# The second layer's bias: from a product on TensorE to a copy by VectorE into the output's bank

### What does this kernel compute?

```python
logits = tokens @ router_w.T
probs = softmax(logits)
rw, re = top_k(probs, 2)
rw = rw / max(rw.sum(-1), 1e-12)
combine = zeros(N, E).at[arange(N), re].set(rw)
out = tokens
for e in range(8):
    h = gelu(tokens @ w1[e] + b1[e])
    y = h @ w2[e] + b2[e]
    out = out + combine[:, e] * y
```

### What does the change do?

The table of the second bias, `b2wide`, now holds every expert's bias in f32 on all 128 partitions, written by one broadcasting DMA into the space of the attention's `qp_all` once that is no longer needed. The three parts and the work that made them are gone. VectorE copies the chunk's row of the table into `y_ps[c % 2]` (`put_bias`), behind the weighted sum that last read that bank, and both products of the second layer accumulate onto it. Each of the two banks is opened once by a product of zeros. The signal that a chunk's weights are ready is now given by the weights' copy itself.

```diff
@@ -106,6 +106,8 @@
 
         r = Region("region_q", NT * 2 * TP)
         qp_all = r.take(P, NT * 2 * TP).rearrange("p (t n) -> p t n", t=NT)
+        r.restart()
+        b2wide = r.take(P, NX * D).rearrange("p (e d) -> p e d", e=NX)
 
         r = Region("region_a", GT * (KW + P) + 2 * NT * P + 2)
         koh = r.take(P, 2 * GT * KW, BF16).rearrange("p (s c n) -> p s c n", s=2, c=GT)
...
@@ -380,10 +376,6 @@
                     sp.dma_start(w_all[:, :, at:at + D], a[name].rearrange("e (k p) f -> k p e f", p=P)[k]
                                  ).then_inc(w_in, 16)
             sp.dma_start(w_all[:, :, 4 * D:WROW], a["b1T"].rearrange("p (e k) -> p e k", e=NX)).then_inc(w_in, 16)
-            sp.wait_ge(b2_step, 5)
-            sp.wait_ge(rows_set, 3)
-            for s in range(3):
-                sp.dma_start(b2all[s:s + 1, :, :].rearrange("a e d -> a (e d)"), b2part[:, s, :]).then_inc(b2_done, 16)
 
             sp.wait_ge(xn_done, NT)
             sp.wait_ge(ctx_used, NT)
@@ -396,6 +388,10 @@
                     r2, e = divmod(t - 2, NX)
                     to, w = ((xs, ROW), (xs_next, WIDE))[r2]
                     sp.dma_start(to[e * CAP:e * CAP + P, :], null[:, 0:w]).then_inc(nulls_stored, 16)
+
+            sp.wait_ge(qn_done, NT)
+            sp.dma_start(b2wide.rearrange("p e d -> p (e d)"),
+                         a["b2"].rearrange("(a e) d -> a (e d)", a=1).to_broadcast([P, NX * D])).then_inc(b2_in, 16)
 
             def load_chunk(c):
                 at = sp.value_load(row_of[0:1, c:c + 1], min_val=0, max_val=RR - P)
@@ -504,15 +499,6 @@
                         nc.gpsimd.indirect_dma_start(
                             win[:, b, :], None, codes,
                             bass.IndirectOffsetOnAxis(start_i[:, b:b + 1], 0)).then_inc(wins_landed[b], 16)
-                if t == 2:
-                    pool.wait_ge(b2_in, 16)
-                    nc.gpsimd.tensor_copy(b2part[:, 0, :], b2own[:]).then_inc(b2_step, 1)
-                    for s in range(2):
-                        pool.wait_ge(b2_step, 2 * s + 1)
-                        nc.gpsimd.tensor_tensor(b2left[:], b2left[:] if s else b2own[:], b2part[:, s, :], ALU.subtract
-                                                ).then_inc(b2_step, 1)
-                        pool.wait_ge(b2_step, 2 * s + 2)
-                        nc.gpsimd.tensor_copy(b2part[:, s + 1, :], b2left[:]).then_inc(b2_step, 1)
                 if t % J == J - 1 and t // J >= 1:
                     split_z(t // J - 1)
             pool.wait_ge(qp_done, NT)
@@ -1153,15 +1139,23 @@
                                     ).then_inc(table_done, 1)
             dve.wait_ge(table_done, 1)
             dve.wait_ge(w_in, 80)
-            dve.wait_ge(b2_done, 48)
+            dve.wait_ge(b2_in, 16)
+            dve.wait_ge(y_open, 1)
+            expert_of = {}
 
             def copy_weights(c):
                 e = dve.value_load(expert_i[0:1, c:c + 1], min_val=0, max_val=NX - 1)
+                expert_of[c] = e
                 if c >= 3:
                     dve.wait_ge(y_ready, c - 2)
-                nc.vector.tensor_copy(wc[:, c % 3, :].rearrange("p (a f) -> p a f", a=1), w_all[:, bass.ds(e, 1), :])
-                nc.vector.tensor_copy(b2c[:, c % 3, :].rearrange("p (a f) -> p a f", a=1), b2all[:, bass.ds(e, 1), :]
+                nc.vector.tensor_copy(wc[:, c % 3, :].rearrange("p (a f) -> p a f", a=1), w_all[:, bass.ds(e, 1), :]
                                       ).then_inc(w_copied, 1)
+
+            def put_bias(c):
+                if c >= 2:
+                    dve.wait_ge(ys_done, c - 1)
+                nc.vector.tensor_copy(y_ps[c % 2][:, 0:D].rearrange("p (a f) -> p a f", a=1),
+                                      b2wide[:, bass.ds(expert_of[c], 1), :]).then_inc(b2_put, 1)
 
             def weigh_rows(c):
                 s = c % XB
@@ -1174,12 +1168,16 @@
                                                xch[:, s, PART:WIDE], ALU.mult, ALU.add).then_inc(ys_done, 1)
 
             copy_weights(0)
+            put_bias(0)
             copy_weights(1)
+            put_bias(1)
             for c in range(NCH):
                 if c + 2 < NCH:
                     copy_weights(c + 2)
                 dve.wait_ge(xch_in[c % XB], (c // XB + 1) * 16)
                 weigh_rows(c)
+                if c + 2 < NCH:
+                    put_bias(c + 2)
 
         @block.tensor
         def _(pe):
@@ -1514,17 +1512,18 @@
 
             def second_layer(c):
                 pe.wait_ge(gelu_done, c + 1)
-                if c >= 2:
-                    pe.wait_ge(ys_done, c - 1)
-                nc.tensor.matmul(y_ps[c % 2][:, 0:D], ones16[:], b2c[:, c % 3, :], start=True, stop=False)
+                pe.wait_ge(b2_put, c + 1)
                 for f in range(2):
                     last = nc.tensor.matmul(y_ps[c % 2][:, 0:D], hT[:, c % 2, f * P:(f + 1) * P],
-                                            wc[:, c % 3, (2 + f) * D:(3 + f) * D], start=False, stop=(f == 1))
+                                            wc[:, c % 3, (2 + f) * D:(3 + f) * D], start=False, stop=(f == 1),
+                                            skip_group_check=True)
                 last.then_inc(y_ready, 1)
 
             pe.wait_ge(pos_read, NR)
             pe.wait_ge(x2_done, NT)
             pe.wait_ge(tkT_done, copies_to(NR))
+            zero(y_ps[0][:, 0:D], True)
+            zero(y_ps[1][:, 0:D], True).then_inc(y_open, 1)
             pe.wait_ge(table_done, 1)
             keep_clock(m0, 20)
             turn_rows(0)
```

More of the change, by code:

```diff
@@ L170, in build @@
         wc = r.take(P, 3 * WROW).rearrange("p (s f) -> p s f", s=3)
-        b2c = r.take(P, 3 * D, BF16).rearrange("p (s f) -> p s f", s=3)
         dst = sb("dst", [TP, EC], I32)
@@ L182, in build @@
         rw = sb("rw", [P, 2, NX])
-        b2all = sb("b2all", [P, NX, D], BF16)
         bp = sb("bp", [TP, D])
@@ L204, in build @@
         null = sb("null", [P, WIDE])
-        b2own = sb("b2own", [P, NX * D // P])
-        b2left = sb("b2left", [P, NX * D // P])
-        b2part = sb("b2part", [P, 3, NX * D // P], BF16)
         e_diff = sb("e_diff", [1, NX, NX])
@@ L297, in build @@
         h1_done, h1_dve, g2_ready, h2_act, h2_dve = map(sem, ("h1_done", "h1_dve", "g2_ready", "h2_act", "h2_dve"))
-        w_in, b2_in, b2_step, b2_done, rows_set, null_set, nulls_stored = map(sem, (
-            "w_in", "b2_in", "b2_step", "b2_done", "rows_set", "null_set", "nulls_stored"))
+        w_in, b2_in, b2_put, y_open, rows_set, null_set, nulls_stored = map(sem, (
+            "w_in", "b2_in", "b2_put", "y_open", "rows_set", "null_set", "nulls_stored"))
         g3_ready, x2_done, stats2_done, var2_done, std2_done, shift2_done, tk_done = map(sem, (
@@ L362, in _ @@
                 sp.dma_start(w3g[q * H2:(q + 1) * H2, :], a["W3T"]).then_inc(gnn_in, 16)
-            sp.dma_start(b2own[:], a["b2"].rearrange("e (q f) -> (e q) f", f=NX * D // P)).then_inc(b2_in, 16)
             sp.dma_start(bp[:], a["bp"].rearrange("(a d) -> a d", a=1).to_broadcast([TP, D])).then_inc(mix_in, 16)
@@ L431, in _ @@
             nc.gpsimd.memset(null[:, D:ROW], NOWHERE).then_inc(null_set, 1)
-            nc.gpsimd.memset(b2all[:], 0.0).then_inc(rows_set, 1)
             nc.gpsimd.memset(rows[0:TP, :, D:ROW], 0.0).then_inc(rows_set, 1)
@@ L455, in set_tables @@
             def set_tables():
-                pool.wait_ge(rows_set, 3)
+                pool.wait_ge(rows_set, 2)
                 nc.gpsimd.affine_select(out=before[:], in_=before[:], compare_op=ALU.is_gt, fill=0.0, base=0,
@@ L471, in set_tables @@
                                allow_small_or_imprecise_dtypes=True).then_inc(rows_set, 1)
-                pool.wait_ge(rows_set, 4)
+                pool.wait_ge(rows_set, 3)
                 nc.gpsimd.tensor_copy(rows[0:TP, :, D], token_of[:]).then_inc(rows_set, 1)
@@ L1104, in _ @@
             dve.wait_ge(cum_done, 1)
-            dve.wait_ge(rows_set, 6)
+            dve.wait_ge(rows_set, 5)
             add_graph(0)
```

### What does the profiler show before the change?

The page is one execution under the profiler, slowest core; times in us unless marked ns, Lnnn a source line. Parts: engine busy times, 40 slices in busy tenths (PEclk is TensorE's granted clock), DMA queues, the critical chain, the costliest instruction groups (busy, mean ns, idle before and its releaser), DMA issues.

```text
span 478.5 us, 9994 instructions
## 1 busy us (share of the span) xinstructions
PE 429.0 (90%) x3238; PEld 320.3 (67%) x3247; DVE 319.2 (67%) x902; ACT 281.4 (59%) x624; POOL 175.6 (37%) x236
## 2 busy tenths in 40 slices
PE   1899999989999999999998987954999999999990
PEld 1687787766566666556555555641899999899990
DVE  3587959857777777777742798667366666666660
ACT  1757455756776777777772586640676776444440
POOL 5056685564111111011110014454244544445442
PEclk9999999999999999999999989785999999999996
DMA  8827111946788879887775001122356555566740
GB/s 214 183 75 230 34 27 49 308 81 122 125 153 151 161 173 182 183 160 156 110 131 111 1 24 59 56 79 83 109 189 187 190 184 159 157 165 188 188 134 0
DMA packets 111457, 63.02 MB, mean 132 GB/s; under 512 B 87754, under 2 KB 101971, under 8 KB 111407
## 3 DMA queue, kind: packets, MB, share of 16 engines
q1 hardware_dynamic: 104222, 47.11, 44.5%
q0 software_dynamic: 6368, 14.44, 8.7%
q10 hardware_dynamic: 816, 0.85, 0.7%
HBM read 22.96 MB, written 21.44 MB: 93 GB/s over the span
## 4 chain that ended last, share of the span: by engine, by line
PE 74%; DVE 7%; ACT 6%; DMA 5%; issue 2%; POOL 2%; another core or an unknown queue 1%; SPq 0%; POOLq 0%; DVEq 0%; ACTq 0%
PE bank L1299 12%; PE bank L1510 12%; PE bank L1521 11%; PE bank L1250 9%; PE bank L1217 5%; PE bank L1330 4%; PE bank L1226 4%; PE bank L1499 3%; PE bank L1193 3%; DMA region_a<-region_a 3%; PE bank L1233 2%; DMA rows<-in_x 2%; PE bank L1310 2%; ACT rows L675 1%; PE bank L1519 1%
## 5 line engine op out<-in xcount | busy, mean ns | idle before, releaser
L633 ACT CAST region_a<-bank 128x500 bf16<-128x500 f32 (+1 forms) x175 | 112.1, 668 | 46.1 <-PE bank L1250 41.9
L1299 PE MATMUL bank<-region_a,region_z 125*64 125x500 bf16 (+1 forms) x525 | 69.8, 361 | 2.5 <-DMA region_a<-region_a 2.5
L1250 PEld LDWEIGHTS bank<-region_a 128*128 128x128 bf16 x625 | 41.2, 101 | 42.6 <-issue 31.0
L1510 PE MATMUL bank<-region_a,region_c 128*128 128x128 f32 x496 | 65.9, 275 | 0.8 <-ACT region_a L709 0.8
L1250 PE MATMUL bank<-region_a 128*128 128x125 bf16 x625 | 64.8, 220 | 1.7 <-ACT region_a L633 1.4
L1521 PE MATMUL bank<-region_c,region_a 128*128 128x256 f32 x248 | 63.7, 379 | 0.0
L1510 PEld LDWEIGHTS bank<-region_a,region_c 128*128 128x128 f32 x496 | 60.2, 191 | 1.7 <-ACT region_a L709 1.3
L717 ACT ACTIVATE region_a<-bank,region_c 128x128 f32<-128x128 f32 x124 | 39.0, 366 | 34.0 <-PE bank L1510 34.0
L528 POOL COPY wide<-den 125x256 f32<-125x256 f32 x25 | 12.9, 516 | 119.4 <-DVE den L940 119.4
L1162 DVE COPY region_c<-region_w 128x1026 f32 x62 | 43.5, 701 | 16.2 <-issue 15.3
L569 POOL DMA_INDIRECT xs_next<-region_a x31 | 31.8, 1027 | 43.8 <-DVE region_a L1173 40.2
(11 more groups left out here) (228 smaller groups left out, 757.0 us busy)
## 6 DMA issues: line engine op xcount, KB each, us to landing
region_a<-xs_next SPq DMA_DIRECT2D x31, 259.0 KB
region_w<-in_w SPq DMA_DIRECT2D x4, 1024.0 KB, 9.6
region_a<-xs SPq DMA_DIRECT2D x31, 131.0 KB
rows<-in_x SPq DMA_DIRECT2D x5, 560.0 KB
xs_next<-null SPq DMA_DIRECT2D x8, 259.0 KB
xs_next<-null SPq DMA_DIRECT2D x1, 1554.0 KB
xs<-null SPq DMA_DIRECT2D x8, 131.0 KB
xs<-null SPq DMA_DIRECT2D x1, 786.0 KB
```

What stands on the lines that cost most here:

```text
L633: nc.scalar.copy(to, count_bank(n)[:, 0:w * TP].rearrange("p (c t u) -> p c t u", c=w, t=NT)).then_inc(adj_done, 1)
L1250: last = nc.tensor.matmul(count_bank(n)[:, (c - lo) * TP:(c - lo + 1) * TP], loh[:, t % 2, c, :], koh[:, t % 2, c, 0:TP], start=True, stop ...
L1299: last = nc.tensor.matmul(block_out(b), zparts[:, t, part, :], adjT[0:TP, t % 2, lo:hi, 0:TP], start=False, stop=False, skip_group_check=True)
L1510: last = nc.tensor.matmul(hid_ps[c % 2][:, f * P:(f + 1) * P], wc[:, c % 3, k * D + f * P:k * D + (f + 1) * P], xT[:, c % 2, k * P:(k + 1) ...
```

### How long did it take before?

| what | value |
|---|---|
| median of 3 runs | 479.07 us (478.78 to 480.69) |
| the profiled execution | 480.46 us, its span 478.5 us |
| PE busy (matmul) | 429.0 us, 90% |
| DVE busy | 319.2 us, 67% |
| ACT busy | 281.4 us, 59% |
| POOL busy | 175.6 us, 37% |
| chain that ended last | PE 74%, DVE 7%, ACT 6%, DMA 5% |
| 350 to 400 us: PE, DVE, ACT busy | 50.00, 32.87, 35.64 us |
| granted clock 350 to 450 us | 1.00 |

### Faster or slower?

The kernel now needs 2.9% more time.

| | before | after |
|---|---|---|
| median | 480.49 us (477.88 to 486.21, 10 runs) | 493.8 us (491.25 to 496.05, 10 runs) |
| span of the profiled execution | 478.5 us | 492.0 us |
| PE busy | 429.0 us | 437.1 us |
| DVE busy | 319.2 us | 333.3 us |
| first to last weighted sum (starts) | 340.60 to 467.78, 127.2 us | 341.05 to 481.29, 140.2 us |

The ratio after to before is 1.0288, with a 95% interval of 1.0261 to 1.0316: the changed kernel is slower by 2.9%, 13.3 us by the medians. The stage of the experts is 13.0 us longer, and it starts within half a microsecond of the same time; so the loss lies there, between one chunk and the next. (The forecast started from 479.07 us, the median of three runs; that of ten is 480.49.)

The account below looks back on a forecast made before the run. The prediction took TensorE's order in the expert stage, 2.09 us a chunk, as the bound: 479.1 us less 6.8 for the bias product plus 1.0 for new TensorE waits gives 473.3 us, range 471.3 to 477.8.

Parts of the forecast that it names:

- The bias copy itself and its wait: VectorE, each chunk of the expert stage: copy into the bank 0.35 us, plus some 0.05 us waiting on the weighted sum.
- the gap ahead of the weights' copy: VectorE, each chunk: idle time before the weights' copy, 0.25 us in the rows used, longer before some copies.
- The bias product is on TensorE's path: Expert stage, TensorE: removing the bias product saves 0.11 us a chunk, 62 times, 6.8 us.
- VectorE should stay just off the path: Expert stage: of VectorE's 0.59 us wait, the change takes 0.26 us net, the shorter period 0.11 us; 0.2 us stay.
- the spare time: VectorE's wait for TensorE's products in the expert stage: 0.59 us a chunk, from 30.7 us over 52.
- It is close: Expert stage: weights' copy starts about 0.4 us later, so TensorE waits where the gap ahead is longer; 1 us lost.
- The strongest way to slower: VectorE's round sets the period: 0.47 us bias copy, two 0.25 us gaps, 2.29 us a chunk, 491.5 us; slower chance 0.07.
- the other end of the estimate: VectorE's bias copy was put at 0.35 us, between a 0.22 us bf16 copy and a 0.47 us scaled sum.
- The setup's smaller work and the load of the wide table: Ahead of the expert stage: less setup work and a 1 MB table load should not move the kernel's end.

### Why was the prediction wrong?

The main cause: with the bias copy behind the weighted sum, VectorE needs 2.30 us a chunk, TensorE only 1.98 us, and so VectorE's round set the period of most of the 62 chunks, where TensorE's had been 2.08 us. The bias copy itself and its wait took 0.57 us where 0.40 was foreseen. Not foreseen at all is what happened to the gap ahead of the weights' copy, in which VectorE's sequencer reads the next expert's number into a register: that gap grew from 0.26 to 0.54 us, because the read could no longer run beneath the weighted sum (0.08 us) and because the read itself became longer (0.2 us, its own cause open). With that read moved one chunk ahead, and every copy kept, the kernel took 477.3 us in the place of 493.8. With the read left where it was and the bias copied ahead of the weighted sum, behind the weights' copy, it took 476.4 us.

Point by point:

- "The bias product is on TensorE's path, 0.11 us a chunk, 6.8 us in all." Right in kind. With the product alone left out of the kernel before, the time fell by 1.1% (0.4 to 1.7%), and a typical chunk took 1.98 us in the place of 2.09. Over the whole kernel about 4 to 5 us came, with an interval of 1.8 to 8.4.
- "VectorE should stay just off the path, 0.2 us stay." This is the step that failed. The forecast came to 1.50 + 0.26 = 1.76 us of VectorE's time a chunk, and the measured round is 105 / 45 = 2.33 us in the stretch of 345 to 450 us. Four terms were too small:
  - the gap ahead of the weights' copy was taken as it was, 0.26 us; it is 0.54 us (+0.28);
  - the spare time was read as a mean, 30.7 us over 52 casts, 0.59 us. But 7.22 us of the 30.7 stand ahead of the first chunk's cast, where the stage begins; the other 51 waited 23.5 us, 0.46 us each (+0.13);
  - the bias copy's wait on the sum ahead of it was put at 0.05 us and took 0.14 us (+0.09);
  - the copy was put at 0.35 us and took 0.43 us (+0.08).

  The two kinds of wait ahead of the cast, in the timeline of the kernel before:

```profile
340.53 0.15 DVE L1170 CAST region_a<-region_a 128x1 int32<-128x1 f32 x1 [7.22 <-PE bank L1521]
...
342.62 0.15 DVE L1170 CAST region_a<-region_a 128x1 int32<-128x1 f32 x1 [0.46 <-PE bank L1521]
```

  Together 0.58 us, and 1.76 + 0.58 = 2.34 us. The first is the largest, but no single one made the failure: without it the round would still be 2.05 us, above TensorE's 1.98 us and about the 2.08 us of before, so that the forecast gain would not have come. Moving the read a chunk ahead took away all 0.54 us of the gap and not just the 0.28 us that were missed; then VectorE had 0.27 us to spare, though the other three stayed as they were.
- "It is close; where the gap is longer, TensorE should wait, 1 us in all." The place was right: TensorE waits ahead of the first layer, for the weights. The size was not. The gap of 0.26 us was the visible rest of a longer thing. The read and its register operations take the sequencer 0.30 + 0.19 + 0.02 us, and before, they began when the sum had been issued, so that 0.47 us of the sum covered them. The bias copy now stands between, with a wait for the end of that sum, and each of the 59 reads behind it began 0.16 us or more after the sum's end. The 0.43 us of the bias copy then cover it in part: with a read of 0.30 us the gap is 0.33 us. The Trainium skill describes the loop in which this happens ("Vector Engine (DVE) Microarchitecture Reference", section 1.2, Instruction fetch and dispatch): an instruction's semaphore wait is made before its opcode is so much as read. The trace agrees as far as it goes: no read passed the bias copy's wait, and with the read ahead of that wait the gaps were 0.1 us in all over 51 copies.
- "The strongest way to slower: 0.15 + 0.47 + 0.25 + 0.47 + 0.25 + 0.70 = 2.29 us a chunk, 491.5 us." Right in kind, VectorE's round as the period, and near in its total: 2.30 us a chunk, 493.8 us. That the total fits is in part luck. The gap and the copy of the bias took 0.14 + 0.43 us and not 0.25 + 0.47, the cast overlaps the sum by 0.08 us, and the gap ahead of the weights' copy, 0.54 us and not 0.25, makes up for all of these. It was given 7 in 100. For an f32 copy of 256 elements into a bank the trace before had no row, but for one out of a bank it had (L948, 0.42 us); the 0.22 us at the other end of the estimate were of bf16 in SBUF. "VectorE: DVE Perf Modes" of the Trainium skill, section "Why PSUM operands drop a tier", says that any PSUM operand keeps an f32 operation at one element a cycle. The 0.43 us, beside 0.70 us for 1026 f32 elements that stay in SBUF, agree with that: the copy into the bank spends more than twice the time per element, though what either copy costs apart from its elements is in these figures too.
- "The setup's smaller work and the load of the wide table should not move the end." Right as far as can be seen: the load of 1 MB landed in 4.8 us, and the first weighted sum began at 341.05 us, 0.45 us later than before, within what this start moves between executions (338.9 to 344.2 us in the other traces).

What stays open: why the read, 0.30 us in every case before (at most 0.33), took 0.42 us in the median and up to 0.80 us after, and was short again, 0.30 us in the median, in both kernels that moved the read or the bias copy. By the estimate from stretches with short reads (2.18 us a chunk) this is about half of the loss. The trace has a hint. GpSimd's indirect DMAs store the chunks' rows through the queue q0, in bursts. Of the 57 reads of the changed kernel from 345 to 480 us, 37 had packets of q0 on over half of the 16 DMA engines' time from 0.2 to 0.3 us after their start, and 33 of these reads took over 0.33 us; of the other 20 only 5 did. In the kernel before only 4 of 56 reads met such a burst, and in the kernels with the read moved ahead and with the bias copied earlier 5 of 57 and 3 of 55. So the new order seems to have put the read where the stores of an earlier chunk run. That they make it longer isn't shown: the four reads of the kernel before that met a burst took 0.30 to 0.31 us, and no run moved the stores alone.

### What carries over to other kernels?

Before work is given to an engine "with time to spare", lay out its round for one step from the timeline, gap by gap, in the new order, and compare it with the new period. Take the spare time of a typical step and not the mean of a group: here one wait of 7.2 us at the stage's start made 0.46 us look like 0.59. An idle time put down to "issue" can be work of the sequencer, as a value read into a register, of which one sees only the part that the instruction ahead doesn't cover. A new wait placed ahead of it uncovers more, and can move it to where it takes longer; so read such values a step early, or put the instruction that waits where its wait is over already. Either one turned a loss of 2.9% into a gain of 0.8 to 0.9%.

### What did the runs show of the hardware?

- A read of one number from SBUF into a register of VectorE took 0.30 us at best, with 0.19 us of register operations and 0.02 us of a range check behind it, and up to 0.80 us in the changed kernel. "DMA: Bandwidth & Descriptors" of the Trainium skill, section "Latency and other measured facts", gives a floor of about 600 ns for a `tensor_load`; here the shortest took 298 ns, and the measurement decides.
- In the kernel that reads the number a chunk ahead, the weights' copy started 0.34 us after the start of a 0.43 us copy, thus before that one's end; an f32 copy into a bank didn't hold back the next copy that doesn't wait for it.
- The same bias copy started 0.14 us after the end of the sum that it waits for in the changed kernel, and 0.09 us before the end of the weights' copy ahead of it in the kernel where its wait was long over. So the wait on the instruction just ahead came to 0.23 us a chunk here.
- With TensorE at 1.98 us a chunk the loads of the rows come into sight: in the kernel that reads a chunk ahead, TensorE waited 3.2 us in all for them (345 to 450 us), and its stage took 2.05 us a chunk in the mean. That is a part of why this kernel gained 4.5 us by its ratio and not 6.8. It doesn't explain the other one, with the bias copied ahead of the sum: there these waits were 0.5 us at most, the stage was 5.1 us shorter than before in its trace, and the ratio gives 3.9 us; where the rest went stays open.
